# First expert and first remaining shared chunk prepared in front of the two phase barriers

## The chip, the cores and the metric

The kernel runs on one core of a Trainium2 chip. Its engines work side by side, each through its own list of instructions, and wait for each other by semaphores: TensorE (PE, matrix products and transposes), VectorE (DVE), ScalarE (ACT), GpSimd (POOL) and SyncE (SP, which here only issues transfers). ACT and POOL issue transfers too. The metric is the device time of one execution in microseconds.

## What is computed

One layer on x of 4 x 1024 x 512 in float32: attention and a mixture of experts, each between layer norms and added to its input. Cut to what matters here:

```python
x = x + layernorm(attn(layernorm(x)))          # 16 heads, linear attention, elu + 1
# experts: every token goes to 4 of 32, at most CAP = 256 tokens to one expert
xe[e_flat, pos] = flat[tok]                    # tokens gathered into slots, per expert
h  = relu2(einsum('ecd,ehd->ech', xe, up_w))   # relu2(x) = max(x, 0) ** 2
ye = einsum('ech,edh->ecd', h, down_w)
routed = sum over the 4 chosen experts of weight * ye
shared = relu2(hidden @ shared_up_w.T) @ shared_down_w.T
x = x + layernorm(routed + shared)
```

## The kernel before, in words

The kernel has three phases, `phase_attention`, `phase_experts` and `phase_shared`. Each opens its own block of instruction lists, its own buffers in SBUF and its own semaphores. Between two blocks stands a barrier: every engine must have come to the end of its list before any begins the next one. Each product is made in three parts (`three`, lines 66 to 68): an operand is split into a rounded high part and the rest, the low part, and high by high, high by low and low by high are added up in PSUM. So whatever PE multiplies must first be split: one engine copies the high part (often ACT), another subtracts it from the original (DVE or POOL).

**Attention.** It goes over 8 chunks of 512 tokens and 4 groups of heads. It ends by writing the normed tokens three times: as rows into the experts' slots (`slots`, by scatters of POOL, line 566), turned (`x2`, for the shared experts) and the sum so far (`x1`). In its last stretch, while the routing of the last chunk is worked out, PE has a second list of work, `fill(k)` for k = 0 to 17: the shared expert for the first two chunks of tokens (FIRST = 2). `first_up(k)` and `first_down(k - 2)` are 12 matmuls each; ACT makes three copies and DVE one subtraction per k. At k = 9 and 17 ACT copies a chunk's result to `x_norm` and SP stores it as `y_first` (line 504). At the end SP waits until that store and the others have landed, and POOL until all scatters have.

**Experts.** For slot e of 32, SP loads expert e's 256 rows (`x_in`, line 1556), its up weights and its down weights (lines 1560 and 1563), two buffers deep. PE's slot e transposes the rows of expert e (line 1661), makes the up projection of expert e - 1 and the down projection of expert e - 2. ACT and DVE split the transposed rows (lines 1589 and 1629); DVE and POOL split the up weights (1626, 1572); ACT and POOL split the down weights (1604, 1576). ACT copies the first half of the output y of expert e - 2 from PSUM (1608), DVE the second (1646), and ACT issues the store of expert e - 3 (1612) into `rows`. The two halves wait for `st_y` of the same buffer, that is, until the store from two experts before has landed. Slots 4 to 31 are a loop. At the end ACT waits until all these stores have landed.

**Shared.** It does the shared expert for the other 6 chunks, c = 0 to 5, each in 8 steps f of 12 up and 12 down matmuls, and adds the routed rows for all 32 tiles of tokens. SP loads the turned tokens of a chunk (line 1787), ACT and DVE split them (1891, 1932). POOL first clears the buffer `got` (1837) and then gathers the four expert rows of each token of a tile, four transfers per tile (1845), two tiles deep: the gather of a tile goes out when DVE has summed the tile two before it. DVE's list in step f of chunk 0 is: the low part of the hidden values (`hid_low`, 1947), then the sum over a gathered tile (`add_rows`, 1958 and 1963), with its statistics if the tile is one of the eight stored in `y_first`. In chunk 0 there is one gathered tile per step. PE's down matmuls of step f wait for `hid_low` of step f, which stands behind the sum of step f - 1.

## Time and profile before

| what | us |
|---|---|
| median of 3 timed runs | 1895.95 (1895.68 to 1897.28) |
| the profiled execution, its own time | 1891.85 |
| its span, first to last instruction | 1890.1 |
| PE busy in the span | 1765.7 (93%) |
| DVE / ACT / POOL busy | 1296.0 / 717.6 / 712.6 |

PE, then, is the engine with the least idle time. All rows below are from the profiled execution; their times count from the start of its span. The first barrier lies at about 1367 to 1372, the second at about 1593 to 1597.

### The profile page before, as it was taken

Reading aid. Unit: us, or ns where it says so; the run is one execution under the profiler, and the core shown is the slowest. Engines: PE = TensorE matmul, PEld = TensorE weight load, DVE = VectorE, ACT = ScalarE, POOL = GpSimd, SP = SyncE. Lnnn points to the kernel's source line nnn. Section 1 sums busy time; section 2 is a strip of 40 time slices with the busy share of each in tenths; the row PEclk is TensorE's granted clock in tenths of the full one; section 3 lists DMA queues with packets and bytes.
Section 4 is the critical chain, followed back from the end, with each engine's and each line's share of the span. In section 5 each row is a group of like instructions: output and inputs, shape, how many; then the busy total and the mean of one; then the engine's idle time right before and its main releaser. Section 6 shows DMA issues by size and latency. Waiting matters only on the chain. (4 is left out here: it accounts for less than half of the span.)

```text
span 1890.1 us, 26891 instructions
## 1 busy us (share of the span) xinstructions
PE 1765.7 (93%) x8625; PEld 1456.1 (77%) x8625; DVE 1296.0 (69%) x3320; ACT 717.6 (38%) x1232; POOL 712.6 (38%) x565
## 2 busy tenths in 40 slices
PE   7889999998989998999998989978989997999998
PEld 5678878877877877877886777767779996778886
DVE  5556666587578588668667669664157886587776
ACT  3334433233332333433333333332345554444443
POOL 1233220034215016214106116242367776665553
PEclk9989999999999999999999999988989998999999
DMA  5449984465556445564544557511189996443222
GB/s 188 144 157 342 336 324 160 161 232 189 190 204 227 150 144 199 205 225 164 199 161 168 200 218 237 190 35 46 42 282 326 322 316 239 134 127 95 86 74 91
DMA packets 139983, 355.78 MB, mean 188 GB/s; under 512 B 26582, under 2 KB 37718, under 8 KB 128344
## 3 DMA queue, kind: packets, MB, share of 16 engines
q1 hardware_dynamic: 101752, 309.33, 46.6%
q10 hardware_dynamic: 17632, 33.04, 5.0%
q0 software_dynamic: 20480, 11.94, 2.3%
q8 instruction: 61, 1.00, 0.2%
q14 instruction: 58, 0.48, 0.1%
HBM read 256.34 MB, written 153.09 MB: 217 GB/s over the span
## 5 line engine op out<-in xcount | busy, mean ns | idle before, releaser
L66 PE MATMUL a_q_ps<-a_wq,a_xq 128*128 128x512 f32 x512 | 203.2, 397 | 6.3 <-DMA a_wq<-wq_split 6.3
L67 PE MATMUL a_q_ps<-a_wq,a_xq 128*128 128x512 f32 x512 | 202.8, 396 | 0.0
L68 PE MATMUL a_q_ps<-a_wq,a_xq 128*128 128x512 f32 x512 | 202.4, 395 | 0.0
L909 DVE SCALAR_TENSOR_TENSOR a_sq<-a_q_exp,a_sq 128x512 f32<-128x512 f32 x128 | 95.0, 742 | 153.9 <-ACT a_sq L700 152.8
L698 ACT ACTIVATE a_q_exp<-a_q_ps 128x512 f32<-128x512 f32 x128 | 76.5, 598 | 320.3 <-PE a_q_ps L68 283.6
L540 POOL TENSOR_TENSOR shared_weights<-a_raw,shared_weights 128x512 fp32r<-128x512 f32 x64 | 83.2, 1300 | 276.4 <-ACT shared_weights L680 276.0
L919 DVE SCALAR_TENSOR_TENSOR a_q_exp<-a_sq,a_ksum 128x128 f32<-128x128 f32 x512 | 178.5, 402 | 0.0
L1845 POOL DMA_INDIRECT s_got<-expert_rows,slot_all x128 | 143.1, 1118 | 70.0 <-issue 34.4
L934 DVE TENSOR_TENSOR a_st<-a_tr_ps,a_st 128x512 fp32r<-128x512 f32 x128 | 88.0, 688 | 103.2 <-ACT a_st L705 103.0
L523 POOL TENSOR_TENSOR a_rstd<-a_mv,a_power 128x1 f32<-128x1 f32 x32 | 17.6, 551 | 344.6 <-DVE a_mv L852 341.6
L66 PE MATMUL a_out_ps<-a_mo_high,a_st 128*128 128x512 f32 x320 | 135.0, 422 | 5.9 <-DVE a_st L934 5.9
L566 POOL DMA_INDIRECT slot_rows<-a_x_norm,a_slot_of x112 | 118.3, 1056 | 53.0 <-issue 30.7
L705 ACT ACTIVATE a_st<-a_tr_ps 128x512 fp32r<-128x512 f32 x128 | 76.6, 598 | 142.1 <-PE a_tr_ps L1289 142.1
L68 PE MATMUL a_out_ps<-a_mo_high,a_st 128*128 128x512 f32 x320 | 127.6, 399 | 0.0
L67 PE MATMUL a_out_ps<-a_mo_high,a_st 128*128 128x512 f32 x320 | 127.4, 398 | 0.0
L66 PEld LDWEIGHTS a_q_ps<-a_wq,a_xq 128*128 128x128 f32 x512 | 98.4, 192 | 29.8 <-DMA a_wq<-wq_split 8.4
L67 PEld LDWEIGHTS a_q_ps<-a_wq,a_xq 128*128 128x128 f32 x512 | 97.6, 191 | 22.0
L68 PEld LDWEIGHTS a_q_ps<-a_wq,a_xq 128*128 128x128 f32 x512 | 97.7, 191 | 21.6
L928 DVE TENSOR_TENSOR a_sq<-a_sq,a_rn 128x512 f32<-128x512 f32 x128 | 93.7, 732 | 4.4
L1576 POOL TENSOR_TENSOR e_down_l<-e_down,e_down_h 128x1024 fp32r<-128x1024 f32 x32 | 80.1, 2504 | 38.4 <-ACT e_down_h L1604 38.4
L1572 POOL TENSOR_TENSOR e_up_l<-e_up,e_up_h 128x1024 fp32r<-128x1024 f32 x32 | 76.8, 2399 | 43.8 <-DVE e_up_h L1626 43.8
L66 PE MATMUL s_up_ps<-s_xt_h,shared_weights 128*128 128x512 f32 x192 | 77.2, 402 | 12.5 <-DVE s_xt_l L1932 12.4
(309 smaller groups left out, 4968.5 us busy)
## 6 DMA issues: line engine op xcount, KB each, us to landing
a_wq<-wq_split SPq DMA_DIRECT2D x56, 1024.0 KB, 7.0
x_turned_split<-shared_weights SPq DMA_DIRECT2D x32, 512.0 KB, 2.6
a_xq<-x_turned_split SPq DMA_DIRECT2D x32, 512.0 KB, 5.3
slot_rows<-a_x_res SPq DMA_DIRECT2D x8, 2048.0 KB, 13.7
e_x_in<-slot_rows SPq DMA_DIRECT2D x32, 512.0 KB, 5.4
e_up<-in_up SPq DMA_DIRECT2D x32, 512.0 KB, 5.8
e_down<-in_down SPq DMA_DIRECT2D x32, 512.0 KB, 4.7
expert_rows<-e_y ACTq DMA_DIRECT2D x32, 512.0 KB, 6.1
```

Source lines behind the costliest of these rows:

```text
L66: pe.matmul(out, lhs[0], rhs[0], start=first, stop=False, skip_group_check=True)
L67: pe.matmul(out, lhs[0], rhs[1], start=False, stop=False, skip_group_check=True)
L68: return pe.matmul(out, lhs[1], rhs[0], start=False, stop=last, skip_group_check=True)
L540: pool.tensor_tensor(wo[:, k % 2, 1, :], raw[:, k % 2, :], wo[:, k % 2, 0, :].bitcast(F32), ALU.subtract).then_inc(p_wo, 1)
L566: pool.indirect_dma_start(slots, bass.IndirectOffsetOnAxis(ap=slot_of[:, t, k:k + 1], axis=0), norm_rows(e)[:, t, :], None, bounds_check=N ...
L909: dve.scalar_tensor_tensor(out=sq[:, s % 2, :], in0=q_exp[:, :], scalar=1.0, in1=sq[:, s % 2, :], op0=ALU.min, op1=ALU.add).then_inc(d_sq, 1)
L919: last = dve.scalar_tensor_tensor(out=q_exp[:, at], in0=sq[:, s % 2, at], scalar=1.0, in1=ksum[:, b % 2, g * D:(g + 1) * D], op0=ALU.mult, ...
L928: dve.tensor_tensor(tokens(sq[:, s % 2, :]), tokens(sq[:, s % 2, :]), rn[:, :].rearrange("p (j a) -> p j a", a=1).to_broadcast([P, HPG, D] ...
L934: dve.tensor_tensor(st[:, s % 2, 1, :], tr_ps[:, :], st[:, s % 2, 0, :].bitcast(F32), ALU.subtract).then_inc(d_tl, 1)
L1572: pool.tensor_tensor(up_l[:, r, :], up[:, r, :], up_h[:, r, :].bitcast(F32), ALU.subtract).then_inc(p_up, 1)
L1576: pool.tensor_tensor(down_l[:, r, :], down[:, r, :], down_h[:, r, :].bitcast(F32), ALU.subtract).then_inc(p_down, 1)
L1845: pool.indirect_dma_start(got[:, r, k, :], None, rows, bass.IndirectOffsetOnAxis(ap=slot_all[:, n, k:k + 1], axis=0), bounds_check=NSLOT - ...
```

## The change

Work of a later phase is moved in front of the barrier ahead of it, and two waits for stores to land are moved behind the barriers. For that, buffers that two phases use are now opened outside them (`Kept`, `KeptForExperts`), and share memory: expert slots lie where the attention phase keeps its output rows (`acc`), the weights where it keeps staged inputs (`stage`, `raw`), expert 0's split weights in `mo_high` and its split rows in `xq`; the experts' output lies in `xt_norm`, and the shared phase's first chunk in `x_norm` and `wq`. The names in the traces of the two kernels differ accordingly.

In front of the first barrier, in `fill` of the attention phase (SP, POOL, ACT, DVE, PE in this order):

```diff
+ if k == 6:
+     sp.wait_ge(p_ft, TPC * FIRST)
+     sp.dma_start(early.weights_in(0, 0), d["up"][0, :, :]).then_inc(early.in_up[0], 16)
+     sp.dma_start(early.weights_in(0, 1), d["down"][0, :, :]).then_inc(early.in_down[0], 16)
+ if k == 10:
+     sp.wait_ge(st_slots, 16 * TOPK * NT)
+     sp.wait_ge(st_mid, 16 * NCH)
+     for r in range(2):
+         sp.dma_start(early.x_in(r), expert_slots(slots, r)).then_inc(early.in_x[r], 16)
+     sp.dma_start(early.weights_in(1, 0), d["up"][1, :, :]).then_inc(early.in_up[1], 16)
+     sp.dma_start(early.weights_in(1, 1), d["down"][1, :, :]).then_inc(early.in_down[1], 16)
  walk(prep, slot, fill)
- sp.wait_ge(st_fy, 16 * FIRST)
...
+ if k == 9:
+     pool.wait_ge(early.d_up, 1)
+     pool.tensor_tensor(early.first_weights(1), early.weights_in(0, 0),
+                        early.first_weights(0).bitcast(F32), ALU.subtract).then_inc(early.p_up, 1)
+     pool.wait_ge(early.a_down, 1)
+     pool.tensor_tensor(early.first_weights(3), early.weights_in(0, 1), ...
...
+ if k == 8:
+     act.wait_ge(early.in_down[0], 16)
+     act.activation(early.first_weights(2), early.weights_in(0, 1), ACT.Copy).then_inc(early.a_down, 1)
+ if k == 2 * SFB + 1:
+     for b, ps in enumerate((ka_ps, kb_ps)):
+         act.wait_ge(early.t_xt, b + 1)
+         act.activation(early.turned_slots(0, 0)[:, 2 * b:2 * b + 2, :], ps..., ACT.Copy).then_inc(early.a_xt, 1)
...
+ if k == 8:
+     dve.wait_ge(early.in_up[0], 16)
+     dve.tensor_copy(early.first_weights(0), early.weights_in(0, 0)).then_inc(early.d_up, 1)
+ if k == 2 * SFB + 1:
+     for b, ps in enumerate((ka_ps, kb_ps)):
+         dve.wait_ge(early.a_xt, b + 1)
+         dve.tensor_tensor(early.turned_slots(0, 1)[...], ps..., ALU.subtract).then_inc(early.d_xt, 1)
...
+ def turn_slots():
+     pe.wait_ge(early.in_x[0], 16)
+     for b in range(KC):
+         for s in range(2):
+             last = pe.transpose(ps[:, at:at + P], early.x_in(0)[:, s, b * P:(b + 1) * P], ident[:, :])
+ if k == 2 * SFB + 1:
+     turn_slots()
  if k >= 2:
      first_down(k - 2)
```

In the expert phase the same steps are left out for expert 0 (and SP's loads for experts 0 and 1), and this is added or taken away (SP, ACT, DVE, then POOL at the start of the shared phase):

```diff
  walk(sp, slot, 0)
+ sp.wait_ge(keep.st_fy, 16 * FIRST)
+ for t in range(TPC):
+     sp.dma_start(keep.x_norm[:, t, :], x2[FIRST * TPC + t, :, :]).then_inc(keep.in_x2[t], 16)
...
      act.activation(y[:, r, 0, :], down_ps[2 * r][:, :], ACT.Copy).then_inc(a_y, 1)
+ if known(e) and e == NE:
+     for t in range(TPC):
+         act.wait_ge(keep.in_x2[t], 16)
+         act.activation(turned_rows(keep, 0, t), turned_in(keep, t), ACT.Copy).then_inc(keep.a_x2, 1)
  if live(e, 3):
      act.dma_start(rows[...], y[:, q, :, :]).then_inc(st_y[q], 16)
  walk(act, slot, 3)
- for r in range(2):
-     act.wait_ge(st_y[r], 16 * (NE // 2))
...
      dve.tensor_copy(y[:, r, 1, :], down_ps[2 * r + 1][:, :]).then_inc(d_y, 1)
+ if known(e) and e == NE:
+     for t in range(TPC):
+         dve.wait_ge(keep.a_x2, t + 1)
+         dve.tensor_tensor(turned_rows(keep, 1, t), turned_in(keep, t), ..., ALU.subtract).then_inc(keep.d_x2, 1)
...
  def before():
+     for r in range(2):
+         pool.wait_ge(keep.st_y[r], 16 * (NE // 2))
      gather(0)
      gather(1)
```

In the shared phase the first chunk's loads, copies and subtractions are gone from the start of SP's, ACT's and DVE's lists. The clearing of `got` and the gathers stay at the start of POOL's list there.

Two places in the lists. SP at the first barrier, before; the two branches are the end of one block and the entry of the next, `shared_first` is `y_first`:

```order
L447 DMA x_mid_rows<-a_acc 128x4x512
L428 DMA x_norm_turned<-a_xt_norm 128x4x512
L504 DMA shared_first<-a_x_norm 128x4x512 x2
L107 UNCONDITIONAL_BRANCH
L1549 UNCONDITIONAL_BRANCH
L1551 DMA e_ident<-in_ident 128x128
L1556 DMA e_x_in<-slot_rows 128x2x512
L1560 DMA e_up<-in_up 128x1024
L1563 DMA e_down<-in_down 128x1024
```

The same place after; `stage_or_expert` and `raw_or_expert` hold the weights, `acc_or_slots` the slots of two experts:

```order
L561 DMA stage_or_expert<-in_up 128x1024
L562 DMA stage_or_expert<-in_down 128x1024
L573 DMA shared_first<-norm_or_turned_in 128x4x512
L567 DMA acc_or_slots<-slot_rows 128x2x512 x2
L568 DMA raw_or_expert<-in_up 128x1024
L569 DMA raw_or_expert<-in_down 128x1024
L573 DMA shared_first<-norm_or_turned_in 128x4x512
L167 UNCONDITIONAL_BRANCH
L1666 UNCONDITIONAL_BRANCH
L1671 DMA acc_or_slots<-slot_rows 128x2x512
```

Six loads, for experts 0 and 1, now stand ahead of the last store and of the branches; the first load behind them is that of expert 2's slots.

ACT at the second barrier, before (from the copies of the last expert's hidden values on):

```order
L1595 ACTIVATE e_relu<-e_up_ps 128x512
L1598 ACTIVATE e_hid_h<-e_hid 128x512
L1608 ACTIVATE e_y<-e_down_ps 128x512
L1612 DMA expert_rows<-e_y 128x2x512
L1608 ACTIVATE e_y<-e_down_ps 128x512
L1612 DMA expert_rows<-e_y 128x2x512 x2
L1502 UNCONDITIONAL_BRANCH
L1877 UNCONDITIONAL_BRANCH
L1891 ACTIVATE s_xt_h<-s_x_in 128x4x128 x4
```

And after (`turned_norm_or_expert_y` is the experts' output y, `wq_or_turned` the high part of the shared phase's first chunk):

```order
L1712 ACTIVATE e_relu<-e_up_ps 128x512
L1715 ACTIVATE e_hid_h<-e_hid 128x512
L1725 ACTIVATE turned_norm_or_expert_y<-e_down_ps 128x512
L1729 ACTIVATE wq_or_turned<-norm_or_turned_in 128x4x128 x4
L1733 DMA expert_rows<-turned_norm_or_expert_y 128x2x512
L1725 ACTIVATE turned_norm_or_expert_y<-e_down_ps 128x512
L1733 DMA expert_rows<-turned_norm_or_expert_y 128x2x512 x2
L1615 UNCONDITIONAL_BRANCH
L2008 UNCONDITIONAL_BRANCH
L2029 ACTIVATE s_relu<-s_up_ps 128x512
```

The four copies moved from behind the branches to a place ahead of the store of expert 29, the first of the last three stores.

## Rows read from the trace of the kernel before

**Rows 1.** Busy time of each engine by stretch (start:end us, length, PE first, PEclk granted).

```profile
1395.00:1590.00 195.00, 194.39 (x1304) 176.94 (x1304) 158.39 (x178) 108.94 (x177) 144.29 (x59) 1.00 0.90 304
1700.00:1750.00 50.00, 50.00 (x215) 40.18 (x215) 35.65 (x69) 23.27 (x39) 29.88 (x30) 1.00 0.30 94
```

**Rows 2.** Timeline of PE at the first barrier (start us, duration us, instruction, idle before).

```profile
1366.30 0.40 PE L68 MATMUL a_out_ps<-shared_weights,a_wq 128*128 128x512 f32 x1
...
1380.76 1.97 PE L1661 MATMUL e_turn_ps<-e_ident,e_x_in 128*128 128x128 f32 x8 [2.60 <-DMA e_x_in<-slot_rows]
...
1386.64 1.03 PE L1661 MATMUL e_turn_ps<-e_ident,e_x_in 128*128 128x128 f32 x8
...
1390.39 0.40 PE L66 MATMUL e_down_ps<-e_down_h,e_hid_h 128*128 128x512 f32 x1
```

**Rows 3.** Timeline of SP, the loading queue, at the first barrier.

```profile
1367.35 0.36 SPq L504 DMA_DIRECT2D shared_first<-a_x_norm  x1
1372.04 0.35 SPq L1551 DMA_DIRECT2D e_ident<-in_ident  x1
```

**Rows 4.** Landing times: store of y_first (KB, us), then loads of slots, line L1556.

```profile
shared_first<-a_x_norm SPq DMA_DIRECT2D x1, 1024.0 KB, 4.3
...
DMA to landing us min/median/max: 3.7/5.4/6.9
```

**Rows 5.** Timeline of PE around the second barrier.

```profile
1584.38 0.36 PE L66 MATMUL e_up_ps<-e_xt_h,e_up_h 128*128 128x256 f32 x1 [0.61 <-issue]
...
1592.96 0.39 PE L68 MATMUL e_down_ps<-e_down_h,e_hid_l 128*128 128x512 f32 x1
1604.89 0.79 PE L66 MATMUL s_up_ps<-s_xt_h,shared_weights 128*128 128x512 f32 x1 [11.54 <-DVE s_xt_l L1932]
```

**Rows 6.** Timeline of POOL and ACT late in the attention phase.

```profile
1305.06 1.28 POOL L550 TENSOR_TENSOR a_wq<-a_sk,a_wq 128x512 fp32r<-128x512 f32 x1 [10.50 <-ACT a_wq L815]
...
1348.19 0.97 POOL L566 DMA_INDIRECT slot_rows<-a_raw,a_slot_of  x1 [0.30 <-issue]
...
1324.77 0.60 ACT L823 ACTIVATE a_q_exp<-a_tr_ps 128x512 f32<-128x512 f32 x1 [2.10 <-PE a_tr_ps L68]
```

**Rows 7.** Timeline of DVE at the start of the last phase.

```profile
1613.59 3.11 DVE L1963 SCALAR_TENSOR_TENSOR s_y_old<-s_got,weight_all,s_y_old 128x512 f32<-128x512 f32 x4
...
1627.31 3.11 DVE L1963 SCALAR_TENSOR_TENSOR s_y_old<-s_got,weight_all,s_y_old 128x512 f32<-128x512 f32 x4 [4.84 <-DMA s_got<-expert_rows,slot_all]
```

**Rows 8.** Timeline of PE, one idle gap ahead of each row.

```profile
1252.36 0.77 PE L66 MATMUL a_q_ps<-a_xq,shared_weights 128*128 128x512 f32 x1 [2.36 <-DVE a_st L934]
...
1646.26 0.50 PE L66 MATMUL s_down_ps<-shared_weights,s_hid_h 128*128 128x512 f32 x1 [1.96 <-DVE s_hid_l L1947]
```

**Rows 9.** Busy time by stretch, at the two gaps of rows 8.

```profile
1252.00:1256.00 4.00, 3.64 (x9) 2.95 (x10) 0.21 (x1) 0.00 (x0) 0.00 (x0) 0.57 0.00 0
1646.00:1650.00 4.00, 3.06 (x12) 2.17 (x12) 3.89 (x7) 0.00 (x0) 3.21 (x4) 1.00 0.84 265
```

**Rows 10.** Stores of expert rows, line L1612, and landing of the last two.

```profile
L1612 ACTq DMA_DIRECT2D expert_rows<-e_y x32: 378/383/423, 1401.0 to 1594.2; - x32
...
expert_rows<-e_y ACTq DMA_DIRECT2D x2, 512.0 KB, 2.8
```

**Rows 11.** Timeline of POOL at the start of the last phase.

```profile
1597.46 3.51 POOL L1837 MEMSET s_got<- 128x4096 f32 x1
1601.85 1.06 POOL L1845 DMA_INDIRECT s_got<-expert_rows,slot_all  x1 [0.88 <-POOL s_got L1837]
...
1617.91 0.97 POOL L1854 TENSOR_TENSOR s_rstd<-s_mv,s_power 128x1 f32<-128x1 f32 x1 [5.69 <-DVE s_mv L1987]
1619.07 1.49 POOL L1845 DMA_INDIRECT s_got<-expert_rows,slot_all  x1 [0.19 <-issue]
```

**Rows 12.** Timeline of ACT and its queue at the end of the experts.

```profile
1589.03 0.39 ACTq L1612 DMA_DIRECT2D expert_rows<-e_y  x1
1589.42 0.58 ACT L1608 ACTIVATE e_y<-e_down_ps 128x512 f32<-128x512 f32 x1
```

215 lines of the change are left out of this document (136 added, 79 removed).

## The prediction, made before the changed kernel was run

> **What bounds the kernel now.** I read the table of stretches first. In the expert phase TensorE (PE) is busy 194.39 us of 195 at the full granted clock, and in the middle of the last phase 50.00 of 50 [rows 1]. So a microsecond that PE loses between phases is lost at the end, and one saved there is saved at the end, unless another engine takes over. Next I read the PE timeline at the two phase changes. At the first one PE's last matmul begins at 1366.30 and lasts 0.40, so PE ends at 1366.70. Behind the barrier it transposes expert 1 at 1380.76, having just waited 2.60 us for its slots, and expert 2 at 1386.64 [rows 2]. From there on the loop runs full. 1386.64 - 1366.70 = 19.94 us pass for work that the loop does in 1.03 us of transposes and 3.75 us per transposes plus up projection (1386.64 to 1390.39). The SyncE rows say what the first part of this is: the store of y_first is issued at 1367.35, and the first instruction behind the barrier comes at 1372.04 [rows 3]. That store needs 4.3 us to land [rows 4]. 1367.35 + 4.3 = 1371.65, so the barrier itself costs 0.39 us behind its last arrival and the wait for the store costs the rest. At the second change PE ends at 1592.96 + 0.39 = 1593.35 and starts again at 1604.89, after 11.54 us [rows 5].
>
> **The change, part by part: work moved in front of the first barrier.** Added in the attention phase are six loads on SP, two casts and copies of 128x1024 (DVE, ACT), two subtractions on POOL, and expert 0's eight transposes with two copies and two subtractions. The same work leaves the expert phase, so the count is equal and only its place matters.
> - Up and down weights of expert 0 wait for POOL's last split of the turned rows, which ends at 1305.06 + 1.28 = 1306.34 [rows 6]. With the slowest landing of a load of that size, 6.9 us [rows 4], they are there at 1313.3. ACT and DVE come to them near 1324, in step k = 8; ACT has 2.10 us of idle in front of 1324.77, and its new copy is twice the 0.60 of that row, 1.2 [rows 6]. DVE's cast stands ahead of the slot arithmetic and moves the last scatters by 1.6 us at most (two of DVE's 0.78, the four of [rows 7] taking 3.11); POOL's subtractions, four times the 1.28 of [rows 6], follow the scatters. I cost this at nothing: POOL's last scatter goes out 18 us ahead of PE's end. Without that cover it would cost 1.6 us for the cast and 5.1 for the subtractions.
> - Slots of experts 0 and 1 wait for all scatters. The last one is issued at 1348.19 [rows 6]. With 0.97 for its issue, 1.6 of delay, 4.3 to land (as the store of a megabyte) and 6.9 for the load, the worst of each, expert 0's slots are in SBUF by 1362.0. PE wants them 12 matmuls of 0.233 us (50 us over 215 [rows 1]) ahead of its end, at 1363.9. That is 1.9 us of cover at the worst.
> - PE's eight transposes now stand in front of its last 12 matmuls: +1.03 us, end 1367.73. The four copies to y_first and SP's issue follow as before, 0.65 us behind PE: 1368.4, issue over at 1368.75. With 0.39 for the barrier the new phase begins at 1369.15 instead of 1372.04.
> - Behind the barrier PE has expert 1's slots already: transposes of expert 1 and the up projection of expert 0, 3.75 us, to 1372.9. Then it needs expert 2's slots, whose load SP issues at 1369.15. **This is the wait that takes over.** The landing of such a load is 3.7 at least, 5.4 in the middle and 6.9 at most [rows 4]. I take the middle, since the megabyte of y_first is in front of it in the queues: 1374.55. **First change: 1386.64 - 1374.55 = 12.1 us gained.** With 3.7 PE itself is the bound (1372.9): 13.7. With 6.9: 10.6, and if the granted clock is at its lower level again, less by what it cost before: 5.88 us from 1380.76 to 1386.64 against 3.75 at full clock, 2.1 us; so 8.5.
>
> **Clock.** A gap of 2.36 us ahead of 1252.36 was followed by half clock (0.57 granted, first matmul 0.77 us); a gap of 1.96 ahead of 1646.26 was not (1.00 granted, 0.50) [rows 8, 9]. The new gaps at the first change are about 1.4 us (1367.73 to 1369.15) and 1.65 (1372.9 to 1374.55), so I take full clock. The Trainium skill ("TensorE: Matmul & The Clock Gate", Part 1) says that the throttled clock is the default and that recent activity releases it; by that, transposes between two gaps are thin activity and the 2.1 us could be lost again, which is the low end above.
>
> **The last waits of the expert phase.** ACT no longer waits for the last stores to land, and POOL does so later, ahead of the gathers. Before, the last store is issued at 1594.2 and lands 2.8 us later [rows 10], 1597.0, and POOL's first large instruction of the next phase starts at 1597.46 [rows 11]. But the change also puts four copies, 0.58 us each like the one at 1589.42, between that copy and the store triggered at 1589.03 (expert 29) [rows 12]. Both halves of expert 31's output go into the buffer that this store empties, and wait for its landing. The store is now triggered at about 1591.7, lands 2.8 later at 1594.5, the halves take 0.7, the last trigger 0.4 and the barrier 0.4: the last phase begins at 1596.0 instead of about 1597.4, **1.4 us earlier** (2.0 if the triggers run further ahead, 0.5 if they come only behind the fourth copy).
>
> **The first remaining shared chunk.** Its loads, copies and subtractions now lie beside PE's last expert, so PE can start at 1596.1 instead of 1604.89, 8.8 us earlier. I do not expect that gain to last, because the last phase's start is paced by POOL's gathers. POOL clears its buffer for 3.51 us and starts the first gather at 1601.85, 4.4 behind the barrier [rows 11]; that work stays where it was. In the trace DVE waits 4.84 us for the third gather (1627.31), and PE later waits 1.96 us for DVE (1646.26) [rows 7, 8]: the chain POOL, gather, DVE, POOL already sets PE's pace in this chunk. So PE gains what this chain gains. Two gathers go out at once, the third waits for DVE's sum over the first. Before, that sum began late, at 1613.59, because DVE came late behind PE's start; POOL sat 5.69 us idle and issued the third at 1619.07 [rows 7, 11]. A gather's data arrive 1627.31 - 1619.07 = 8.24 us after its first issue. After the change: 1596.0 + 4.4 + 8.24 = 1608.6 for the first gather, DVE then takes 1617.91 - 1613.59 = 4.32, POOL 1.16 to the next issue: 1614.1 against 1619.07. **Second change: 4.9 us gained** (4.97, rounded down), of which 1.4 is the barrier. Low end 0.5 (nothing but the barrier, at its worst), high end 8.8 + 2.1 = 10.9 (PE's own start and clock).
>
> **Sum.** 12.1 + 4.9 = 17.0 us. The profiled execution took 1891.85 us (span 1890.1), so the sum gives 1874.9 for it; the median of the timed runs is 1895.95, and 1895.95 - 17.0 = **1879.0**.
>
> **Rivals.**
> 1. The gathers do not bind: PE's 8.8 us come through, 12.1 + 8.8 = 20.9, 1875. For it: later in this phase PE is busy 50.00 of 50 [rows 1]. Against: the 4.84 and 1.96 us of waits above. Chance 0.14.
> 2. One change gives only its low end: 8.5 + 4.9 = 13.4, or 12.1 + 1.4 = 13.5, both 1882.5. For it: y_first is still draining when expert 2's slots are asked for; the clock. Chance 0.20.
> 3. PE starts late behind the barrier because its instructions are not there. The only PE rows with such a wait are those behind a branch, as at 1584.38 (0.61 us) [rows 5]; a fetch as slow as the fastest load, 3.7, would move PE's first 3.75 us to 1376.6 and cost 2.05 at the first change, and nothing at the second, where PE waits for gathers: 1881. Against: POOL is at work at 1597.46, 0.5 behind the last landing. Chance 0.05. The Trainium skill ("Runtime: NRT & Kernel Launch", Instruction fetch mechanics) states such a rule: a taken branch to a page that is not loaded forces a fetch before execution goes on. The trace before cannot decide it for PE, which waited for data there.
> 4. The loads in front of the barrier come too late and PE waits for them there, so that nothing is won: expert 0's slots 1.9 + 17 us later than worked out. Nothing in the profile is so slow: 0.04, within 0.2% of the time before (about what a measurement of this kernel can tell from no change).
> 5. Slower: DVE's cast stands in front of the slot arithmetic. Each microsecond that expert 0's up weights land after 1324 moves the last scatters and the slots by one. After 1.9 us PE waits, and from 17 us more, a landing at 1343, the kernel is slower than before; at 1353 it would be 1906. That is 37 us and more after the issue, against 6.9 for the slowest load. Chance 0.03.
>
> **Range and chances.** The forecast has 0.54. Its own bounds are 1876 to 1881; with rivals 1 to 3 the range is 1873.5 to 1885. Faster by over 0.2%: 0.54 + 0.14 + 0.20 + 0.05 = 0.93; within 0.2%: 0.04; slower: 0.03.
>
> **What would show it.** In the profile after: SP's first load behind the first barrier about 0.4 us behind the issue of y_first; expert 2's transposes some 7 us behind PE's last attention matmul, with a wait for the load of slots in front; the expert loop as full as now. At the second change PE starting about 2.8 us behind its last expert matmul, POOL's first gather 4.4 behind the barrier, and PE waiting 3 us and more for DVE's low half of the hidden rows early in chunk 0. The forecast is wrong if PE runs through that chunk without waiting, if the half clock comes back, or if the store of expert 29 holds the barrier longer than 1.5 us.

## The result, and the profile after

| | before | changed | ratio (95%) |
|---|---|---|---|
| median of the timed runs | 1895.82 us (4 runs) | 1870.44 us (4 runs, 1868.33 to 1872.65) | 0.9874 (0.9855 to 0.9893) |
| predicted | | 1879.0 us (1873.5 to 1885.0) | |
| span of the traced execution | 1890.1 us | 1870.5 us | |

The change makes the kernel faster, as forecast, but the medians differ by 25.4 us where 17.0 were forecast, and 1870.44 lies below the range. The two traces differ by 19.6. So there are two questions: did the steps give what they were said to give, and where do the other 6 us come from? One run of the last kernel in the table below took 1937.41 us, counts as a slow run and is left out of its ratio.

The page after, slices of the span (busy tenths, 40 slices) and PE's granted clock (in tenths; in the tables 1.00 is 2.4 GHz and 0.50 is 1.2 GHz, the two levels):

```profile
PE   6889999999989998999999889978999999899998
...
PEclk9989999999999999999999999988999999999999
```

Table of stretches of the changed kernel, same columns as in [rows 1]: the expert loop, and the middle of the last phase. Both are as full of PE as before, so what the change gained, it gained at the phase changes.

```profile
1382.00:1577.00 195.00, 194.39 (x1300) 176.39 (x1298) 169.99 (x177) 108.72 (x179) 141.79 (x59) 1.00 0.93 307
1700.00:1750.00 50.00, 50.00 (x218) 40.55 (x217) 35.41 (x66) 22.41 (x37) 30.43 (x29) 1.00 0.33 102
```

**First barrier.** PE timeline of the changed kernel, to be held against [rows 2] (the first row is the first four of expert 0's eight transposes, now in front; the next the last matmul in front of the barrier; then experts 1, 2 and 3):

```profile
1363.00 0.60 PE L1596 MATMUL a_ka_ps<-ident,acc_or_slots 128*128 128x128 f32 x4
...
1366.38 0.39 PE L68 MATMUL a_out_ps<-shared_weights,wq_or_turned 128*128 128x512 f32 x1
1368.58 1.06 PE L1783 MATMUL e_turn_ps<-ident,acc_or_slots 128*128 128x128 f32 x8 [1.81 <-PEq L167]
...
1373.85 1.09 PE L1783 MATMUL e_turn_ps<-ident,acc_or_slots 128*128 128x128 f32 x8 [1.34 <-DMA acc_or_slots<-slot_rows]
...
1380.41 1.03 PE L1783 MATMUL e_turn_ps<-ident,acc_or_slots 128*128 128x128 f32 x8
```

SP at the same place, against [rows 3], and the landing of the load issued at 1368.38:

```profile
1367.43 0.38 SPq L573 DMA_DIRECT2D shared_first<-norm_or_turned_in  x1
1368.38 0.38 SPq L1671 DMA_DIRECT2D acc_or_slots<-slot_rows  x1
```

```profile
DMA to landing us min/median/max: 5.4/5.4/5.4
```

PE had no wait for expert 0's slots (none stands in the row at 1363.00), it is 1.81 us in the barrier, and then waits 1.34 for expert 2's slots, which land 5.4 us behind their issue. From the end of the last attention matmul to expert 2's transposes it is 7.08 us (1373.85 - 1366.77) instead of 19.94.

**Second barrier.** PE (against [rows 5] and [rows 8]), ACT with its queue (against [rows 12]), POOL (against [rows 11]) and DVE (against [rows 7]) of the changed kernel:

```profile
1579.92 0.39 PE L68 MATMUL e_down_ps<-e_down_h,e_hid_l 128*128 128x512 f32 x1
1582.13 0.47 PE L66 MATMUL s_up_ps<-wq_or_turned,shared_weights 128*128 128x512 f32 x1 [1.82 <-PEq L1615]
...
1599.80 0.50 PE L66 MATMUL s_down_ps<-shared_weights,wq_or_turned 128*128 128x512 f32 x1 [3.73 <-DVE s_hid_l L2070]
...
1614.53 0.60 PE L66 MATMUL s_down_ps<-shared_weights,wq_or_turned 128*128 128x512 f32 x1 [1.86 <-DVE s_hid_l L2070]
```

```profile
1576.13 0.39 ACTq L1733 DMA_DIRECT2D expert_rows<-turned_norm_or_expert_y  x1
1576.40 0.58 ACT L1725 ACTIVATE turned_norm_or_expert_y<-e_down_ps 128x512 f32<-128x512 f32 x1
1576.88 2.18 ACT L1729 ACTIVATE wq_or_turned<-norm_or_turned_in 128x512 fp32r<-128x512 f32 x4
1579.10 0.60 ACT L1725 ACTIVATE turned_norm_or_expert_y<-e_down_ps 128x512 f32<-128x512 f32 x1
```

```profile
1581.97 3.52 POOL L1966 MEMSET s_got<- 128x4096 f32 x1
1586.37 1.07 POOL L1974 DMA_INDIRECT s_got<-expert_rows,slot_all  x1 [0.88 <-POOL s_got L1966]
...
1599.21 0.97 POOL L1983 TENSOR_TENSOR s_rstd<-s_mv,s_power 128x1 f32<-128x1 f32 x1 [2.62 <-DVE s_mv L2110]
1600.37 1.49 POOL L1974 DMA_INDIRECT s_got<-expert_rows,slot_all  x1 [0.19 <-issue]
```

```profile
1594.88 3.12 DVE L2086 SCALAR_TENSOR_TENSOR s_y_old<-s_got,weight_all,s_y_old 128x512 f32<-128x512 f32 x4 [4.69 <-DMA s_got<-expert_rows,slot_all]
```

PE starts the last phase 1.82 us behind its last expert matmul instead of 11.54, and then gives much of it back: it waits 3.73, 1.86 and, further on in this chunk and at the start of the next, 0.72, 0.90 and 0.49, 7.7 us in all, for DVE, which stands behind sums over gathered tiles.

### The profile page after: what moved, and what is told of

It reads as the page before. It is cut to its first block and busy times, and to the rows that moved or that the text cites. A ratio compares the mean times of both kernels' runs of the same rounds, so it can differ in the third digit from the quotient of the medians.

```text
span 1870.5 us, 26882 instructions
## 1 busy us (share of the span) xinstructions
PE 1755.2 (94%) x8625; PEld 1452.9 (78%) x8625; DVE 1308.6 (70%) x3320; ACT 716.0 (38%) x1232; POOL 711.1 (38%) x565
## 5 line engine op out<-in xcount | busy, mean ns | idle before, releaser
L66 PE MATMUL a_q_ps<-wq_or_turned,xq_or_turned_slots 128*128 128x512 f32 x512 | 203.0, 396 | 9.8 <-DMA wq_or_turned<-wq_split 9.8
L68 PE MATMUL a_q_ps<-wq_or_turned,xq_or_turned_slots 128*128 128x512 f32 x512 | 202.2, 395 | 0.0
L67 PE MATMUL a_q_ps<-wq_or_turned,xq_or_turned_slots 128*128 128x512 f32 x512 | 202.0, 395 | 0.0
L608 POOL TENSOR_TENSOR shared_weights<-raw_or_expert,shared_weights 128x512 fp32r<-128x512 f32 x64 | 83.1, 1299 | 274.5 <-ACT shared_weights L755 274.1
L66 PE MATMUL a_out_ps<-mo_high_or_expert,a_st 128*128 128x512 f32 x320 | 135.1, 422 | 5.9 <-DVE a_st L1020 5.9
L634 POOL DMA_INDIRECT slot_rows<-norm_or_turned_in,a_slot_of x112 | 118.4, 1057 | 53.2 <-issue 30.7
L68 PE MATMUL a_out_ps<-mo_high_or_expert,a_st 128*128 128x512 f32 x320 | 127.0, 397 | 0.0
L67 PE MATMUL a_out_ps<-mo_high_or_expert,a_st 128*128 128x512 f32 x320 | 126.9, 396 | 0.0
L66 PEld LDWEIGHTS a_q_ps<-wq_or_turned,xq_or_turned_slots 128*128 128x128 f32 x512 | 97.9, 191 | 33.0 <-DMA wq_or_turned<-wq_split 12.0
L67 PEld LDWEIGHTS a_q_ps<-wq_or_turned,xq_or_turned_slots 128*128 128x128 f32 x512 | 97.6, 191 | 21.9
L68 PEld LDWEIGHTS a_q_ps<-wq_or_turned,xq_or_turned_slots 128*128 128x128 f32 x512 | 97.4, 190 | 21.5
L1388 PEld LDWEIGHTS a_tr_ps<-ident,a_sq 128*128 128x128 f32 x512 | 64.6, 143 | 27.5 <-DVE a_sq L1014 11.0
L1388 PE MATMUL a_tr_ps<-ident,a_sq 128*128 128x128 f32 x512 | 79.4, 279 | 6.7 <-DVE a_sq L1014 6.7
L66 PE MATMUL a_out_ps<-shared_weights,a_st 128*128 128x512 f32 x192 | 84.5, 440 | 0.4 <-DVE a_st L1020 0.4
```

Source lines behind the costliest of these rows:

```text
L66: pe.matmul(out, lhs[0], rhs[0], start=first, stop=False, skip_group_check=True)
L67: pe.matmul(out, lhs[0], rhs[1], start=False, stop=False, skip_group_check=True)
L68: return pe.matmul(out, lhs[1], rhs[0], start=False, stop=last, skip_group_check=True)
L608: pool.tensor_tensor(wo[:, k % 2, 1, :], raw[:, k % 2, :], wo[:, k % 2, 0, :].bitcast(F32), ALU.subtract).then_inc(p_wo, 1)
L634: pool.indirect_dma_start(slots, bass.IndirectOffsetOnAxis(ap=slot_of[:, t, k:k + 1], axis=0), norm_rows(e)[:, t, :], None, bounds_check=N ...
L1388: last = pe.transpose(tr_ps[:, at], sq[:, s % 2, at], ident[:, :])
```

## The experiments

Every kernel was timed in 4 to 12 runs beside the kernel before and traced once. The timed runs scatter by more than most of these edits are worth, so the table also cuts each traced span at two places that all kernels share: the end of PE's last matmul of the attention phase (A), and the end of its last expert matmul. Each number is the start of a PE row plus its duration, or the span, and differences of these.

| kernel | ratio to before (95%) | A ends at | A to last expert matmul | from there to the end | A to the end |
|---|---|---|---|---|---|
| before | | 1366.70 | 226.65 | 296.75 | 523.40 |
| before, again | 1.0001 (0.9985 to 1.0017) | 1365.04 | 227.08 | 296.28 | 523.36 |
| changed | 0.9874 (0.9855 to 0.9893) | 1366.77 | 213.54 | 290.19 | 503.73 |
| changed, 2nd group | 0.9918 (0.9895 to 0.9941) | 1357.67 | 215.12 | 289.91 | 505.03 |
| changed, 3rd group | 0.9904 (0.9880 to 0.9928) | 1362.07 | 215.29 | 289.84 | 505.13 |
| changed, 4th group | 0.9900 (0.9869 to 0.9932) | 1368.60 | 215.39 | 289.61 | 505.00 |
| first half only | 0.9925 (0.9902 to 0.9949) | 1365.11 | 215.35 | 295.24 | 510.59 |
| wait for y_first back | 0.9916 (0.9893 to 0.9939) | 1371.59 | 215.89 | 291.02 | 506.91 |
| expert 2's slots early | 0.9876 (0.9852 to 0.9899) | 1373.43 | 213.51 | 290.26 | 503.77 |
| expert 2's loads ahead of y_first | 0.9912 (0.9881 to 0.9942) | 1361.43 | 212.70 | 289.27 | 501.97 |
| wait for expert rows back | 0.9900 (0.9874 to 0.9926) | 1362.09 | 215.41 | 292.80 | 508.21 |
| clearing by two engines | 0.9889 (0.9864 to 0.9913) | 1358.45 | 213.55 | 289.10 | 502.65 |
| tiles later, first order | 0.9890 (0.9855 to 0.9925) | 1370.94 | 215.76 | 290.30 | 506.06 |
| tiles later, second order | 0.9891 (0.9865 to 0.9917) | 1364.86 | 215.91 | 290.93 | 506.84 |
| tiles later, third order | 0.9916 (0.9891 to 0.9942) | 1362.82 | 215.96 | 289.62 | 505.58 |
| second order and two engines | 0.9905 (0.9881 to 0.9929) | 1369.62 | 216.14 | 290.84 | 506.98 |
| three buffers | 0.9877 (0.9843 to 0.9911) | 1367.32 | 214.54 | 286.24 | 500.78 |
| three buffers, second order | 0.9898 (0.9872 to 0.9924) | 1363.11 | 216.06 | 286.83 | 502.89 |
| these and expert 2's loads | 0.9879 (0.9850 to 0.9908) | 1367.04 | 212.60 | 286.76 | 499.36 |
| three buffers and expert 2's loads | 0.9880 (0.9841 to 0.9918) | 1364.48 | 212.57 | 285.65 | 498.22 |

What the table can tell: the last stretch of the four traces of the changed kernel agrees within 0.6 us. The middle stretch has two values where nothing ahead of the experts was edited, 213.5 in two traces and 214.5 to 216.1 in eleven. They go with PE's wait for expert 2's slots: 1.34 and 1.32 us in the two traces, 2.65 to 2.81 in the eleven. Why that load lands sooner in some executions was not tried.

### How much is scatter: both kernels again

Unchanged kernels, before (once) and changed (three times, on three chips).

> The kernel before, unchanged, to see its spread. In the first pair of profiles the changed kernel is 19.6 us shorter (span 1890.1 to 1870.5), in the medians 25.4 us (1895.8 to 1870.4). Theory A: the kernel before has two groups of times, near 1891.8 and near 1896, and the profile the prediction was made from was of the lower group, while its base was a median of the upper one; then 10 or so runs fall into both groups and the like-for-like gain is about 23 us. Theory B: all timed runs lie near 1896 and only the profiled execution is lower, so that the prediction's base was right and 25 us are truly gained.

> The changed kernel, unchanged, for its spread and a second trace. Theory A: two groups again, near 1868.4 and 1872.4, and one stretch of the two traces, the same in every kernel, differs by about 4 us. Theory B: a single group near 1870.5 with no such stretch.

> The changed kernel again, for its spread. In the traces so far the end of PE's last attention matmul lies between 1357.7 and 1373.4 us, for the same work, while the time from there to the end is 523.4 us in both traces of the kernel before and 503.7 and 505.0 in those of the changed one. My theory: the gain is 19.0 - 1.0 (expert 0's transposes, now in front) = 18 us, and the rest of the first 25.4 us is scatter of the attention phase, so the ratio comes out at 0.9905 +- 0.0015. Rival: the first ratio, 0.9874, is typical of the kernel; then it comes again.

> The changed kernel once more, beside the version above, on the same chip and against the same runs of the kernel before. My theory: 18 us gained, ratio 0.9905; the time from the end of attention to the end 504 to 505. Rival: the first ratio, 0.9874, again.

The 77 timed runs of the kernel before, from all groups, have a median of 1890.9 (1882.8 to 1900.1, standard deviation 4.3), the 22 of the changed kernel 1872.5 (1864.5 to 1881.1, 4.1). There are no two groups, so theory A was wrong in that, and B in holding 1896 for typical. The means differ by 19.1 us, within about 2 (1.96 times the root of 4.3²/77 + 4.1²/22). The first ratio, 0.9874, did not come again: 0.9918, 0.9904, 0.9900.

The scatter lies in the attention phase, which the change hardly touches. In the four traces of the changed kernel the last attention matmul begins anywhere from 1357.28 to 1368.21, here the second and the fourth group's:

```profile
1357.28 0.39 PE L68 MATMUL a_out_ps<-shared_weights,wq_or_turned 128*128 128x512 f32 x1
```

```profile
1368.21 0.39 PE L68 MATMUL a_out_ps<-shared_weights,wq_or_turned 128*128 128x512 f32 x1
```

From there on the traces of one kernel agree: 523.40 and 523.36 for the kernel before, 503.73 to 505.13 for the changed one. One place where attention scatters, PE's waits between 820 and 890 us in the two traces of the kernel before, the first and the repeated one (all its waits in this stretch):

```profile
824.31 0.50 PE L66 MATMUL a_ka_ps<-shared_weights,a_kv_h 128*128 128x512 f32 x1 [1.89 <-DVE a_mo_high L904]
889.42 0.66 PE L1289 MATMUL a_tr_ps<-a_ident,a_sq 128*128 128x128 f32 x4 [1.42 <-DVE a_sq L928]
```

```profile
821.72 0.50 PE L66 MATMUL a_ka_ps<-shared_weights,a_kv_h 128*128 128x512 f32 x1 [1.89 <-DVE a_mo_high L904]
843.07 0.50 PE L66 MATMUL a_q_ps<-a_wq,a_xq 128*128 128x512 f32 x1 [1.99 <-DMA a_wq<-wq_split]
888.74 0.66 PE L1289 MATMUL a_tr_ps<-a_ident,a_sq 128*128 128x128 f32 x4 [1.40 <-DVE a_sq L928]
```

The same load of weights is in time in one execution and 1.99 us late in the other. Why a load is late in one and not in the other was not tried.

### The two halves apart: first half only

The turned tokens of the last phase's first chunk are loaded and split behind the second barrier again (SP, ACT and DVE each at the start of its list there), and ACT waits for the last stores:

```diff
-            for t in range(TPC):
-                sp.dma_start(keep.x_norm[:, t, :], x2[FIRST * TPC + t, :, :]).then_inc(keep.in_x2[t], 16)
...
             walk(act, slot, 3)
+            for r in range(2):
+                act.wait_ge(st_y[r], 16 * (NE // 2))
...
-            walk(lambda: None, slot, after)
+            walk(first_turned, slot, after)
```

> Only the first half of the change: in front of the second barrier nothing is loaded or split, and ACT waits there again for the last stores of expert rows. My theory, by the first trace of the changed kernel: the first barrier gave 12.8 us and the second 6 to 6.5, so this kernel is 6.5 us slower than the changed one, about 1877, and PE starts its last phase some 11 us behind its last expert matmul again. Rival: the second half gives the rest of the 25.4 us, 12.6, because PE no longer starts late; then 1883.

PE's start of the last phase in this kernel:

```profile
1580.07 0.39 PE L68 MATMUL e_down_ps<-e_down_h,e_hid_l 128*128 128x512 f32 x1
1591.73 0.80 PE L66 MATMUL s_up_ps<-wq_or_turned,shared_weights 128*128 128x512 f32 x1 [11.28 <-DVE wq_or_turned L2056]
```

The stretch behind the last expert matmul is 295.24, 5.4 more than the 289.9 of the changed kernel (mean of four). PE started 9.5 us later (11.28 against 1.82) and lost only 5.4: the second half of the change gives back about 4 us, as the prediction said it would. The rival's 12.6 is out.

### What took over at the first barrier: three edits

Wait back in front of the barrier:

```diff
             walk(prep, slot, fill)
+            sp.wait_ge(st_fy, 16 * FIRST)
             sp.wait_ge(st_mid, 16 * NCH)
```

> The changed kernel with one wait put back: SP waits in front of the first barrier until y_first has landed. My theory: the barrier comes 4.3 + 0.4 us behind the issue at 1367.4 instead of 0.9 behind it, and the load of expert 2's slots, which PE waits for, is issued that much later: 3.8 us slower, about 1874.3. Rival: something else (expert 1's split weights) ends that wait about as late, so that only 1 us or less is lost, 1871.

PE in this kernel, and in the changed kernel's second trace:

```profile
1377.15 1.94 PE L1784 MATMUL e_turn_ps<-ident,acc_or_slots 128*128 128x128 f32 x8 [5.57 <-PEq L167]
1382.50 1.03 PE L1784 MATMUL e_turn_ps<-ident,acc_or_slots 128*128 128x128 f32 x8
1389.00 1.04 PE L1784 MATMUL e_turn_ps<-ident,acc_or_slots 128*128 128x128 f32 x8
```

```profile
1359.47 1.06 PE L1783 MATMUL e_turn_ps<-ident,acc_or_slots 128*128 128x128 f32 x8 [1.81 <-PEq L167]
1366.10 1.51 PE L1783 MATMUL e_turn_ps<-ident,acc_or_slots 128*128 128x128 f32 x8 [2.69 <-DMA acc_or_slots<-slot_rows]
1374.18 1.03 PE L1783 MATMUL e_turn_ps<-ident,acc_or_slots 128*128 128x128 f32 x8
```

My 3.8 us did not come. The barrier is 5.57 us of PE's time instead of 1.81, but then PE does not wait for expert 2's slots at all, and the middle stretch is 215.89 against 215.1 to 215.4 in three of the four traces of the changed kernel: 0.5 to 0.8 us. Against the first trace alone it would be 2.3. So up to the last expert matmul the wait for y_first that was moved behind the barrier is worth less than 1 us against most executions: with it moved, PE waits 2.7 us for expert 2's slots a little later instead. To the end of the kernel it is 1.8 to 1.9 us (506.91 against 505.0 to 505.1), but the extra 1.1 lies in the last stretch, which the edit does not touch, and one trace cannot tell whether it belongs to the edit. That the gain of the first half comes from the loads, splits and transposes in front follows by exclusion; no kernel here has them alone. Behind both gaps PE ran at the lower clock for a while (transposes of 1.94 and 1.51 us instead of 1.03; granted clock 0.66 in the 10 us behind A in this kernel).

Expert 2's slots also in front of the barrier, in half of the buffer for the experts' output:

```diff
+                    sp.wait_ge(st_norm, 16 * NCH)
+                    sp.dma_start(third_slots(keep), expert_slots(slots, 2)).then_inc(keep.in_third, 16)
...
+                    third = known(e) and e == 2
+                    if third:
+                        pe.wait_ge(keep.in_third, 16)
+                    else:
+                        pe.wait_ge(in_x[r], 16 * i + 16)
```

> The changed kernel, but expert 2's slots are loaded in front of the first barrier too, into half of the buffer that holds the experts' output later; the load behind the barrier stays and is not waited for by PE. My theory: that load is the wait that took over (1.3 us in one trace of the changed kernel, 2.7 in another, with half clock behind it in the second), so it is gone, expert 1's split weights are the next to be late, within 0.5 us, and the stretch from PE's end of attention to expert 3's transposes (13.6 and 16.5 us) becomes 12.5 to 13: 1 to 3.5 us gained. Rival: the queue is the limit and the weights of expert 2, which are behind, come as late; then the stretch stays at 14 to 16.5.

PE no longer waits for slots: 12.47 us from A to expert 3's transposes, against 13.64 and 16.51, as the theory said; the stated rival had 14 to 16.5. But expert 3's step then takes 7.51 us instead of 6.5, with idle time of 0.24 and 0.64 us in front of its transposes and products; the second ends 0.1 us behind POOL's split of expert 2's up weights (1385.24 + 2.37), for whose landing DVE's cast ahead of it had waited 1.17 us. So against the first trace nothing is left at the last expert matmul (213.51 against 213.54); against the other three, where the lower clock followed the wait, 1.6 to 1.9 us are. So the rival's cause, the weights behind in the queue, does hold one step later.

All of expert 2's loads asked for ahead of the store of y_first:

```diff
+                if k == 2 * SFB + 1:
+                    sp.wait_ge(early.p_up, 1)
+                    sp.dma_start(early.weights_in(0, 0), d["up"][2, :, :]).then_inc(early.in_up[0], 16)
+                    sp.wait_ge(early.p_down, 1)
+                    sp.dma_start(early.weights_in(0, 1), d["down"][2, :, :]).then_inc(early.in_down[0], 16)
+                    sp.wait_ge(early.t_xt, 2)
+                    sp.dma_start(early.x_in(0), expert_slots(slots, 2)).then_inc(early.in_x[0], 16)
                 if k in (SFB + 1, 2 * SFB + 1):
...
-                if live(e) and (not known(e) or e >= 2):
+                if live(e) and (not known(e) or e >= 3):
```

> The changed kernel, but expert 2's up and down weights and its slots are also asked for in front of the first barrier, ahead of the store of y_first in SP's list, into the buffers of expert 0 once POOL and PE are done with them; the loads behind the barrier begin with expert 3. My theory: the wait that took over at the first barrier is the megabyte of y_first in front of expert 2's slots in the queues; with these loads ahead of it PE doesn't wait behind the barrier (2.7 us now, and half clock for one stretch behind it), and the sum of the two stretches from PE's end of attention to its last expert matmul falls from 215.3 (six traces; 213.6 in two without the half clock) to 212.5 or less, 2 to 3 us. Rival: expert 3's loads, now the first behind y_first, are late in their turn and the gain is under 1 us, as when the slots alone were early.

PE at the barrier in this kernel (experts 1 to 4):

```profile
1363.23 1.06 PE L1790 MATMUL e_turn_ps<-ident,acc_or_slots 128*128 128x128 f32 x8 [1.81 <-PEq L167]
...
1367.01 1.03 PE L1790 MATMUL e_turn_ps<-ident,acc_or_slots 128*128 128x128 f32 x8
...
1373.51 1.03 PE L1790 MATMUL e_turn_ps<-ident,acc_or_slots 128*128 128x128 f32 x8
...
1380.94 1.04 PE L1790 MATMUL e_turn_ps<-ident,acc_or_slots 128*128 128x128 f32 x8
```

No wait and no half clock: 212.70, and 212.60 and 212.57 in the two kernels below that contain the edit, 2.6 to 2.7 us less than the 215.3 of three traces of the changed kernel (0.9 less than the 213.5 of the first). Expert 3's step still takes 7.43 us instead of 6.5, this time not for a load: PE's 0.69 us of idle in it end 0.1 us behind the same split (1372.76 + 2.38), which stood behind another split in POOL's list. So the wait that took over is the load of expert 2's slots, issued only behind the barrier, as the prediction had it, and front-loading one more expert removes it. That the megabyte of y_first ahead of it in the queues makes it late, as my theory says, is not shown: this edit also issues the load earlier. Landing of that load with y_first already landed (the first of these three edits), and behind y_first (the changed kernel's second trace):

```profile
DMA to landing us min/median/max: 5.2/5.2/5.2
DMA to landing us min/median/max: 6.8/6.8/6.8
```

The four traces of the changed kernel have 5.4, 6.8, 6.7 and 6.8, so with y_first ahead the load took 0.2 to 1.6 us longer; the other 5.2 are the load without it.

### The second barrier and the gathers

ACT's wait for the last stores back in front of the barrier:

```diff
             walk(act, slot, 3)
+            for r in range(2):
+                act.wait_ge(st_y[r], 16 * (NE // 2))
```

> The changed kernel with one wait put back: ACT waits in front of the second barrier until the last stores of expert rows have landed. My theory: the barrier comes 2.5 us later (landing 2.8 us behind the trigger), the chain of gathers and all behind it by the same, so the stretch from the last expert matmul to the end grows from 290 to 292.5, although POOL would then not have to wait itself. Rival: POOL waits for the same landing anyway and its clearing is no longer than that, so nothing is lost: 290.

```profile
1581.76 0.47 PE L66 MATMUL s_up_ps<-wq_or_turned,shared_weights 128*128 128x512 f32 x1 [4.26 <-PEq L1615]
```

PE's row at the barrier: 4.26 us instead of 1.82, and 292.80 to the end instead of 289.9, 2.9 longer. The moved wait is worth 2.4 to 2.9 us here: the landing now passes under POOL's clearing.

Clearing shared by POOL and DVE, half each:

```diff
-            pool.memset(got[:, :, :, :], 0.0).then_inc(p_set, 1)
+            pool.memset(got[:, 1, :, :], 0.0).then_inc(p_set, 1)
             pool.wait_ge(p_set, 2)
+            pool.wait_ge(d_set, 1)
...
+            dve.memset(got[:, 0, :, :], 0.0).then_inc(d_set, 1)
```

> The changed kernel, but the buffer for gathered rows is cleared by two engines at the start of the last phase, POOL one half (1.76 us, half of 3.52) and DVE, which is idle there, the other. My theory: the chain POOL, gather, DVE paces PE in chunk 0, so the first gather starts 1.5 to 1.8 us earlier behind the barrier and the stretch from the last expert matmul to the end, 290.2 and 289.9 us, becomes 288.3. Rival (gathers do not bind, PE's start and clock do): it stays at 290.

POOL in this kernel:

```profile
1573.66 1.81 POOL L1966 MEMSET s_got<- 128x2048 f32 x1
1576.95 1.06 POOL L1975 DMA_INDIRECT s_got<-expert_rows,slot_all  x1 [1.48 <-issue]
```

The first gather goes out 3.29 us behind the start of the clearing instead of 4.40, 1.1 earlier, and the stretch to the end is 289.10, 0.8 less than 289.9. The direction is the theory's, the size (1.5 to 1.8 and 288.3 were expected) is at the edge of what one trace tells.

Three other orders for the eight tiles of y_first, with fewer gathered tiles in chunk 0 (each entry is chunk and step, then the tile; the first, second and third order in this sequence, and a run of the second with the shared clearing):

```diff
-        OLD_AT = {(0, 0): 0, (0, 2): 1, (0, 4): 2, (0, 6): 3, (1, 4): 4, (2, 4): 5, (3, 4): 6, (4, 4): 7}
+        OLD_AT = {(0, 2): 0, (0, 6): 1, (1, 4): 2, (2, 2): 3, (2, 6): 4, (3, 4): 5, (4, 2): 6, (4, 6): 7}
+        OLD_AT = {(0, 2): 0, (0, 4): 1, (0, 6): 2, (1, 0): 3, (1, 4): 4, (2, 4): 5, (3, 4): 6, (4, 4): 7}
+        OLD_AT = {(0, 2): 0, (0, 6): 1, (1, 0): 2, (1, 4): 3, (2, 2): 4, (3, 2): 5, (4, 2): 6, (4, 4): 7}
```

> The changed kernel, but DVE, POOL and SP take up the eight tiles stored in y_first later: two in the last phase's chunk 0 instead of four, none in its first step, so six gathers in chunk 0 instead of eight. My theory: PE's waits for DVE in chunk 0 (3.7 + 1.9 + 0.7 + 0.9 + 0.5 = 7.7 us) shrink to 1 or less, and the stretch from the last expert matmul to the end falls from 290 to 283 or 284, unless the later chunks get waits for it. Rival (PE's waits are set by something else than the gathers, and the clock costs the rest): 288 or more.

> The changed kernel with the first four tiles of y_first taken up one pair of steps later: at steps 2, 4, 6 of chunk 0 and 0 of chunk 1, the other four where they were. My theory: the chain of gathers gets one step of PE, 5.6 us, more time before PE needs what stands behind it, so PE's 7.7 us of waits in chunk 0 fall to about 2, and nothing is pushed to chunks 2 and 4, where the run with steps 2 and 6 of them got 8.5 us of new waits: the stretch from the last expert matmul to the end falls from 290 to 284.5. Rival: the last phase as a whole is bound by POOL and DVE, and the waits come back later whatever the order: 289 to 290.

> The changed kernel with the tiles of y_first at steps 2 and 6 of chunk 0, 0 and 4 of chunk 1, 2 of chunks 2, 3 and 4, and 4 of chunk 4. My theory: no wait in chunk 0 as in the earlier such run, and none at the ends of chunks 2 and 4, since no tile of y_first is summed at step 6 there, next to the next chunk's closing sums: the stretch from the last expert matmul to the end falls to 283. Rival, as for the other order: 289 to 290, with the waits later.

> Both: tiles of y_first one pair of steps later (steps 2, 4, 6 and chunk 1's step 0), and the buffer for gathered rows cleared by POOL and DVE, half each. Theory: the 2 us of waits that the later order leaves in chunk 0 fall by the 1.0 to 1.7 us that the gathers start earlier, so 283.5 from the last expert matmul to the end. Rival: as the order alone, within 0.3.

PE's waits in the first order (its only ones over 0.3 us behind the barrier), and the largest of the second:

```profile
1725.71 0.50 PE L66 MATMUL s_down_ps<-shared_weights,wq_or_turned 128*128 128x512 f32 x1 [0.95 <-DVE s_hid_l L2070]
1733.91 0.47 PE L66 MATMUL s_down_ps<-shared_weights,wq_or_turned 128*128 128x512 f32 x1 [2.34 <-DVE s_y L2096]
...
1820.13 0.51 PE L66 MATMUL s_down_ps<-shared_weights,wq_or_turned 128*128 128x512 f32 x1 [0.95 <-DVE s_hid_l L2070]
1835.83 0.76 PE L66 MATMUL s_up_ps<-s_xt,shared_weights 128*128 128x512 f32 x1 [4.24 <-ACT s_relu L2029]
```

```profile
1646.04 0.76 PE L66 MATMUL s_down_ps<-shared_weights,wq_or_turned 128*128 128x512 f32 x1 [7.75 <-DVE s_y L2096]
```

My theory of the order fell three times. The 7.7 us of waits leave chunk 0 and come back where the tiles were put, 8.5 us in the first order; in the second they stand in one piece in front of chunk 1's first down product, which needs the sum over chunk 0's last tile; in the third the largest are 2.90 and 4.15. All four kernels end 289.6 to 290.9 us behind the last expert matmul. The clearing by two engines gave nothing on top of the second order.

Three buffers for gathered tiles instead of two, in the changed kernel's own order and in the second one:

```diff
-        got = sb("got", [P, 2, TOPK, C])
+        got = sb("got", [P, 3, TOPK, C])
...
-                    n, r = gathers[i], i % 2
-                    pool.wait_ge(d_sum, max(TOPK * (i - 1), 0))
+                    n, r = gathers[i], i % 3
+                    pool.wait_ge(d_sum, max(TOPK * (i - 2), 0))
...
-            pool.memset(got[:, :, :, :], 0.0).then_inc(p_set, 1)
+            pool.memset(got[:, 0, :, :], 0.0).then_inc(p_set, 1)
...
+            dve.memset(got[:, 1:3, :, :], 0.0).then_inc(keep.st_fy, 1)
```

The edit also shares out the clearing: POOL clears the first buffer, DVE the other two.

> The changed kernel with three buffers for gathered tiles instead of two (POOL clears the first, DVE the other two at the start of the last phase). My theory: a gather can go out only when DVE has summed the tile two before it, so a pair of tiles takes 13.4 us where PE's two steps take 11.2; with three buffers the gathers go out early enough, PE's waits in chunk 0 behind the first one (3.7 + 1.9 + 0.7 + 0.9 + 0.5) fall to the first alone and that by 1 us, 2.5 to 3, and the stretch from the last expert matmul to the end falls from 290 to 285. Rival: POOL's issue of four transfers per tile (5.2 us) and DVE's list are the limit, and it stays within 1 us of 290, as with all three other orders of the tiles.

> Three buffers for gathered tiles, and the first four tiles of y_first at steps 2, 4 and 6 of chunk 0 and 0 of chunk 1. Theory: the first sum over a gathered tile is then no longer ahead of what PE wants first, and the 7.75 us wait in front of chunk 1's first down product, which this order had with two buffers, is gone with the third buffer: 282.5 to 283.5 from the last expert matmul to the end, PE's own work. Rival, POOL or DVE as the limit: 288 or more.

PE's waits in the changed order with three buffers, to the end of chunk 1:

```profile
1601.18 0.54 PE L66 MATMUL s_down_ps<-shared_weights,wq_or_turned 128*128 128x512 f32 x1 [1.92 <-DVE s_hid_l L2074]
...
1628.92 0.50 PE L66 MATMUL s_up_ps<-s_xt,shared_weights 128*128 128x512 f32 x1 [1.04 <-DVE s_xt L2063]
...
1674.67 0.50 PE L66 MATMUL s_up_ps<-wq_or_turned,shared_weights 128*128 128x512 f32 x1 [0.84 <-DVE wq_or_turned L2063]
```

POOL of the same kernel, the last transfer of the second tile and the first of the third, which no longer waits for a sum (14.8 us behind the start of POOL's list, where it was 18.4 with two buffers):

```profile
1596.99 1.00 POOL L1974 DMA_INDIRECT s_got<-expert_rows,slot_all  x1 [0.30 <-issue]
1598.30 1.16 POOL L1974 DMA_INDIRECT s_got<-expert_rows,slot_all  x1 [0.31 <-issue]
```

286.24 instead of 289.9: 3.7 us, a little under the theory's 5. The shared clearing can account for little of it: the first gather goes out 3.97 us behind the start of POOL's clearing (1587.49 - 1583.52) instead of 4.40, 0.4 earlier, and 1.1 earlier gave 0.8 above. So two buffers were a limit, as the prediction had it, not POOL's or DVE's work alone. With the second order it is 286.83; the wait in front of chunk 1's first down product is 5.58 there instead of 7.75, not gone, so what of it is left is not the depth of two.

### Both causes removed

> The two together: expert 2's loads in front of y_first, three buffers and the later order of the first tiles of y_first. Theory: the gains add, 2 to 3 us at the first barrier and 6 to 7 in the last phase, so that the time from the end of attention to the end is 495.5 instead of 504.5; by the clock some 1 per cent of the kernel before is then 1.45. Rival: as the better one of its parts alone.

> The changed kernel with three buffers for gathered tiles and expert 2's loads in front of the store of y_first, the tiles of y_first where the changed kernel has them. Theory: the two gains measured apart, 2.6 us in front of the last expert matmul (212.7 instead of 215.3) and 3.8 behind it (286.2 instead of 290), add to 6.4 us, so that 499 us pass from PE's end of attention to the end, against 504 to 505 in the changed kernel and 523.4 in the kernel before; the ratio to the kernel before comes to 0.987. Rival: as three buffers alone, 501 to 502.

These are the diffs above together. In the traces the gains add: 499.36 us from A to the end with the second order, 498.22 with the changed kernel's order, 6.5 less than the 504.7 of the changed kernel (mean of four). The 495.5 expected of the first of the two was missed, because the second order gave nothing on top of three buffers. The timed runs cannot tell that much: 0.9880 (0.9841 to 0.9918) beside 0.9900 (0.9869 to 0.9932) for the changed kernel on the same chip. Against the kernel before it is faster; against the changed kernel, only the traces say so.

## Why the prediction was right or wrong

The direction, the wait that takes over and the chain of gathers were right; the time was wrong, and two terms and the way from the sum to the median failed.

- **First barrier, 12.1 us (8.5 to 13.7).** Measured, from A to the last expert matmul: 226.9 before (two traces), 213.5 to 215.4 in the four traces of the changed kernel, so 11.5 to 13.3, less the 1.03 of transposes now in front of A: 10.4 to 12.3, and 11.0 on the mean. In the first trace the takeover came as worked out, slots 5.4 us behind their issue and full clock behind the gap. In the other three the load took 6.7 to 6.8, PE waited 2.66 to 2.70, and the lower granted clock followed, which the prediction had as its low end. The steps "I take the middle" and "I take full clock" hold for one of four. The Trainium skill ("TensorE: Matmul & The Clock Gate", Part 1) says that the throttled state is the default and that activity releases it; the loss that the prediction read from this came in those three traces and not in the first.
- **The wait for y_first.** The prediction had the barrier 2.9 us earlier with PE's end 1.03 later, so 3.9 us nearer to PE's end. It came 3.7 nearer (SP's first transfer behind it 1.61 us behind A instead of 5.34), and the load behind it took most of that back: 0.5 to 0.8 us to the last expert matmul with the wait put back, 1.9 at most to the end.
- **Last waits of the experts, 1.4 us.** This step failed. "The store is now triggered at about 1591.7", 2.7 later than before because of ACT's four copies, did not happen: the trigger came at 1576.13, 4.18 us ahead of PE's end, where before it was 4.32 ahead [rows 12], although five ACT instructions that stand ahead of it in the list ran later. POOL began its clearing 1.66 us behind PE's last expert matmul (1581.97 against 1580.31) instead of 4.11 (1597.46 against 1593.35): 2.45 us gained where 1.4 was forecast, above the 2.0 that the prediction gave as the most. The Trainium skill ("Advanced Engine Details and Errata", Engine Queue Depths) gives ScalarE's queue 8 entries on this chip; the five instructions passed here are within that.
- **Gathers pace the first chunk, 4.9 us.** This held nearly row by row (measured in brackets): first gather 4.4 us behind POOL's start (4.40), DVE's first sum 8.24 behind that gather (8.51), its statistics 4.32 later (4.33 to POOL's row at 1599.21), the next gather 1.16 later (1.16). Rival 1, that PE's own start counts, is out: PE waited 3.73 us as announced. The other traces bear it out: in the second and third the granted clock was 0.70 and 0.75 in the first 5 us behind the last expert matmul and PE then waited only 2.40 and 2.35 us, in the first and fourth it was 1.00 and PE waited 3.73 and 3.31, and the stretch to the end is the same within 0.6. In all the second change gave 6.6 us (296.5, mean of two, to 289.9, mean of four), 1.7 more than forecast, of which 1.1 is the barrier; the kernel with the first half only prices it at 5.4 in its one trace.
- **Sum.** 17.0 forecast. From A to the end the traces say 523.4 - 504.7 - 1.0 = 17.6, the timed runs of all groups 19.1 within 2. That the sum comes so near is in part luck: the first term was 1.1 too large on the mean, the second 1.7 too small.
- **Where 1870.44 comes from.** The step that failed is "the median of the timed runs is 1895.95, and 1895.95 - 17.0 = 1879.0" together with a range made of the steps' bounds alone. Three runs within 1.6 us looked like a firm base, but 77 runs reach from 1882.8 to 1900.1 around 1890.9; the traced execution at 1891.85 was the nearer one. 1890.9 - 17.0 = 1873.9, against 1872.5 for the 22 runs of the changed kernel. So of the 8.5 us between forecast and result, 5.1 are the base, 1.4 the gain (18.4 between these medians) and 2.0 the four runs of the result. The medians of the kernel before in the five later groups lie between 1888.8 and 1891.9; whether the first 1895.95 was chance or the chip it ran on is not shown. With a standard deviation of 4.1 the mean of four runs strays by 2.1, and the four of the first result were 2 us on the low side. A range for a median of four runs needs some 4 us on either side for this alone, which the prediction left out; with it, 1870.4 would have been inside. The remark that 0.2% can be told from no change is also too bold for three or four runs.
- **Rivals.** One change at its low end only (2) is out: 10.4 to 12.3 and 6.6, although the lower clock it named did come. The instruction fetch (rival 3) did not show: PE's first matmul stands 1.81 and 1.82 us behind its last one at the two barriers, and only 0.77 and 0.62 us behind the last work of another engine in front of them (SP's issue of y_first, 1367.43 + 0.38, and ACT's last trigger, 1579.18 + 2.33). Of the Trainium skill's rule on taken branches ("Runtime: NRT & Kernel Launch", Instruction fetch mechanics) no longer stall than that is to be seen here. Late loads (4) and DVE's cast (5) cost nothing: DVE's cast ran at 1323.72 for 0.69 us, and POOL's last scatter went out 18.8 us ahead of PE's end (1347.99), before 18.5.

## What to carry to other kernels

When work is moved in front of a barrier, ask what the first thing behind it needs that is not moved, and what stands ahead of that in its queue: a wait taken away from a barrier came back, for the most part, as a wait for the next load. When PE's start is no longer late, look for the loop of buffers that paces the work behind it; changing its order only moved the waits, a third buffer removed half of them. And before a gain of 1% is read from a few runs, learn the scatter of the kernel and cut the traces at a place behind the part that scatters.

## What was not expected of the hardware

- Executions of the changed kernel differ by 10.9 us at the end of attention (A from 1357.67 to 1368.60) with the same instructions, and by 1.4 us in what follows (503.73 to 505.13).
- ACT's queue let a transfer's trigger pass five compute instructions that stand ahead of it in the list: the trigger ran at 1576.13, the five from 1576.40 to 1579.10.
- Where PE waits for nothing else, a block change takes it 1.81 to 1.84 us from its last matmul to its first in nearly every trace; in the first trace of the changed kernel all but 0.77 (first barrier) and 0.62 (second) of it is the end of other engines' lists.
- The load of expert 2's slots behind the barrier took 5.4 us in one trace and 6.7 to 6.8 in the others of the same kernel. Behind a gap of 1.34 the eight transposes took 1.09 us, behind 2.69 they took 1.51, and the stretch of that trace (the second group's) from 1366 to 1374 had a granted clock of 0.79:

```profile
1366.00:1374.00 8.00, 7.90 (x44) 7.46 (x45) 4.38 (x6) 2.80 (x5) 4.75 (x2) 0.79 0.89 326
```
